# Neighbour maximum of a graph layer: two more gathered neighbours for one row block, narrower first products, ranks by one scan

**Trace summary.** One profiled execution on the slowest core, in us unless ns is written; L12 is line 12 of the kernel. 1 busy time (PEld: TensorE's weight loads), 2 busy tenths in 40 slices (PEclk: granted clock), 3 DMA queues, 4 the chain that ended last, 5 costly groups with the idle time before them and its releaser, 6 DMA issues.

```text
span 1298.0 us, 24404 instructions
## 1 busy us (share of the span) xinstructions
PE 1231.3 (95%) x6928; PEld 707.6 (55%) x6928; DVE 1087.8 (84%) x2096; ACT 956.3 (74%) x1028; POOL 907.5 (70%) x806
## 2 busy tenths in 40 slices
PE   1999999999999999999999999999999985999994
PEld 0444454445444544445444544444445475999994
DVE  7989897989798989898989898989888764556876
ACT  2796978798869886987799688968896652555553
POOL 1678566776777677757775778677758654777665
PEclk9999999999999999999999999999999998999998
DMA  8634333433333424433433343334243495336754
GB/s 232 143 83 130 83 100 77 129 104 94 91 110 105 117 72 116 117 97 79 131 102 91 96 124 91 91 96 123 59 112 121 120 168 114 92 98 175 205 167 147
DMA packets 181187, 149.35 MB, mean 115 GB/s; under 512 B 85218, under 2 KB 159332, under 8 KB 181092
## 3 DMA queue, kind: packets, MB, share of 16 engines
q1 hardware_dynamic: 146752, 92.16, 28.8%
q0 software_dynamic: 25088, 51.50, 14.0%
q10 hardware_dynamic: 9252, 4.67, 1.3%
HBM read 97.80 MB, written 33.67 MB: 101 GB/s over the span
## 4 chain that ended last, share of the span: by engine, by line
PE 57%; DVE 16%; issue 13%; ACT 4%; SPq 3%; POOL 3%; DMA 2%; DVEq 1%; POOLq 0%; ACTq 0%
PE slot L1286 40%; PE slot L1385 9%; DVE onehot L874 5%; PE rk_ps L1394 4%; DVE agg L884 2%; ACT onehot L623 2%; POOL dispatched L561 2%; DVE shared L776 1%; SPq L464 1%; ACT xs L637 1%; POOL near L550 1%; PE slot L1369 1%; DVE shared L788 1%; DMA xin<-in_x 1%; DVE stats L838 1%
## 5 line engine op out<-in xcount | busy, mean ns | idle before, releaser
L1286 PE MATMUL slot<-onehot,xparts 128*128 128x512 f16 x4352 | 956.2, 380 | 29.9 <-DVE onehot L874 27.8
L550 POOL DMA_INDIRECT near<-feat,nb_row x512 | 595.9, 1164 | 260.5 <-issue 154.9
L1286 PEld LDWEIGHTS slot<-onehot,xparts 128*128 128x128 f16 x4352 | 424.8, 98 | 528.8 <-issue 37.2
L623 ACT ACTIVATE onehot<-onehot,one 128x2048 f16<-128x2048 f16 x190 | 368.8, 1989 | 0.0
L615 ACT ACTIVATE onehot<-rank_t,slot_bias 128x2048 f16<-128x2048 f16 x96 | 186.7, 1992 | 94.7 <-PE slot L1286 94.7
L884 DVE TENSOR_TENSOR agg<-slot,agg 128x512 f32<-128x512 f32 x256 | 174.6, 682 | 61.1 <-PE slot L1286 57.0
L615 ACT ACTIVATE onehot<-shared,slot_bias 128x2048 f16<-128x2048 f16 x94 | 182.7, 1991 | 49.7 <-PE slot L1286 41.1
L599 POOL DMA_INDIRECT pair_rows<-onehot x144 | 154.2, 1071 | 58.1 <-issue 49.8
L561 POOL DMA_INDIRECT dispatched<-pay,pos_i x128 | 152.5, 1191 | 59.6 <-issue 38.1
L1385 PE MATMUL slot<-onehot,xs 128*128 128x128 f32 x1152 | 156.0, 279 | 6.8 <-DVE xs L1098 5.1
L783 DVE TENSOR_TENSOR_SCAN shared<-shared,rk_ps 128x1024 f16<-128x1024 f16 x64 | 146.3, 2286 | 2.2
(11 more groups left out here) (151 smaller groups left out, 791.5 us busy)
## 6 DMA issues: line engine op xcount, KB each, us to landing
adj_in<-in_adj SPq DMA_DIRECT2D x64, 512.0 KB, 4.3
onehot<-dispatched SPq DMA_DIRECT2D x144, 64.5 KB, 1.9
near<-feat,nb_row POOLq DMA_INDIRECT x512, 2.5
near<-pair_rows SPq DMA_DIRECT2D x14, 512.0 KB, 5.0
dispatched<-fill SPq DMA_DIRECT2D x16, 322.5 KB, 9.2
xin<-in_x SPq DMA_DIRECT2D x8, 512.0 KB
feat<-xs SPq DMA_DIRECT2D x8, 512.0 KB, 4.2
shared<-in_L_ffn_w SPq DMA_DIRECT2D x2, 2048.0 KB, 12.8
```

The costliest lines, as they stand in the source:

```text
L550: pool.indirect_dma_start(out=near[:, i, c, :], out_offset=None, in_=feat[:, :], in_offset=bass.IndirectOffsetOnAxis(ap=nb_row[:, h, i, c: ...
L623: last = act.activation(part, part, ACT.Relu, bias=one[:, 0:1], scale=-1.0)
L1286: last = pe.matmul(bank[r][:, :], xparts[:, h, j, part_, :], onehot[:, r, j * CH:(j + 1) * CH], start=(j == 0 and part_ == 0), stop=(j == ...
```

**Timings so far.**

- median of 3 runs: 1302.95 us (1302.51 to 1303.99)
- the profiled execution's own time: 1299.75 us
- its span: 1298.0 us
- PE busy: 1231.3 us (95%)
- DVE busy: 1087.8 us (84%)
- ACT busy: 956.3 us (74%)
- POOL busy: 907.5 us (70%)
- granted TensorE clock: 0.991 of full speed
- PE share of the chain that ended last: 57%

**Reference program.**

```python
mask = A != 0
scores = jnp.where(mask, -jnp.arange(N), -jnp.inf)
vals, idx = jax.lax.top_k(scores, 25)          # the first 25 neighbours
feats = jnp.where((vals > -jnp.inf)[..., None], X[idx], -jnp.inf)
agg = feats.max(axis=2)
agg = jnp.where((degree <= 25)[..., None], jnp.maximum(agg, 0.0), agg)
x = x + relu(concat([X, agg], -1) @ W + b)     # X = layernorm(x)
x = x + moe(layernorm(x))                      # 16 experts, the best two of each token
```

**Patch.** Ranks: the product of membership and count is dropped. Marks of one half are scanned with each mark added twice, once at its own place and once at the next, so that the running sum is rank - 0.5 at a neighbour and another value elsewhere; the searches and one-hots compare with halves. The second operand of the scan is a copy of the marks that ScalarE puts into PSUM (for the first chunk it is read from SBUF).

Gathers: the last row block of each chunk gathers 10 neighbours, the others 8 as before. Slots 0 and 1 then need only 384 of the 512 columns, in the one-hot, in the 16 products and in the maximum. VectorE searches a second time for the last block.

ScalarE: one-hots of five slots instead of six; it also copies the product of slot 0 into the accumulator, which VectorE did. The places in the lists of counting and searching move.

```diff
+    XG = 2
+    XT = CT - 1
+    SHORT = CH - P
-    ACT_SLOTS = (1, 4, 7, 10, 13, 16)
+    ACT_SLOTS = (1, 4, 8, 11, 14)
-    COUNT_AT, FIND_AT, ROWS_AT = (0, 2, 5, 10), (1, 3, 7, 11), 12
+    COUNT_AT, FIND_AT, ROWS_AT = (0, 2, 5, 9), (2, 4, 7, 11), 12
...
+        def drawn(i):
+            return SG + XG if i == XT else SG
+        def columns(s):
+            return SHORT if s < XG else CH
+        def blocks_of(v, s):
+            return v.rearrange("p (j c) -> p j c", c=CH)[:, :, 0:columns(s)]
...
+                for c in range(drawn(i) - SG):
+                    pool.indirect_dma_start(
+                        out=near_x[:, c, :], out_offset=None, in_=feat[:, :],
+                        in_offset=bass.IndirectOffsetOnAxis(ap=nb_row[:, h, CT, c:c + 1].bitcast(u32), axis=0))\
                         .then_inc(s_near[i], 16)
...
-                    act.activation(onehot[:, ring(h, s), part], rank_t[h][:, part], ACT.Abs,
-                                   bias=slot_bias[:, s:s + 1]).then_inc(s_dist, 1)
+                    act.activation(blocks_of(onehot[:, ring(h, s), part], s), blocks_of(rank_t[h][:, part], s), ACT.Abs,
+                                   bias=slot_bias[:, s:s + 1], scale=2.0).then_inc(s_dist, 1)
...
+            def copy_marks(k, i):
+                act.wait_ge(s_member, CT * k + i + 1)
+                act.wait_ge(s_running, CT * k + i)
+                act.activation(marks_ps[:, :], marks[:, i % 2, 2:N + 2], ACT.Copy).then_inc(s_copied, 1)
...
+            def first_max(k, h):
+                act.wait_ge(s_slot, S * k + 1)
+                wait(act, s_fin, k - 1)
+                act.activation(agg[:, h, 0:columns(0)], bank[ring(h, 0)][:, 0:columns(0)], ACT.Copy).then_inc(s_max, 1)
...
-                dve.tensor_scalar(member[:, i, :], adj_in[:, i, :], 0.0, None, ALU.not_equal).then_inc(s_member, 1)
+                dve.tensor_scalar(marks[:, i % 2, 2:N + 2], adj_in[:, i, :], 0.0, 0.5, ALU.not_equal, ALU.mult).then_inc(s_member, 1)
...
-                dve.tensor_tensor_scan(running[:, i, :], member[:, i, :], nought.broadcast_to([P, N]), 0.0, ALU.add, ALU.max)\
+                if not first:
+                    dve.wait_ge(s_copied, CT * (k - 1) + i + 1)
+                dve.tensor_tensor_scan(running[:, i, :], marks[:, i % 2, 1:N + 1],
+                                       marks[:, i % 2, 2:N + 2] if first else marks_ps[:, :], 0.0, ALU.add, ALU.add)\
                     .then_inc(s_running, 1)
...
-            def rank_members(k, i):
-                dve.wait_ge(s_running, CT * k + i + 1)
-                dve.tensor_tensor(member[:, i, :], member[:, i, :], running[:, i, :], ALU.mult).then_inc(s_ranked, 1)
...
-                last = dve.max_index(found[:, i, :], wanted[:, :], member[:, i, :])
-                if i == CT - 1:
+                last = dve.max_index(found[:, i, :], wanted[:, :], running[:, i, :])
+                if i == XT:
+                    last = dve.max_index(found[:, CT, :], wanted_x[:, :], running[:, i, :])
                     last.then_inc(s_top, 1)
...
+                if i == XT:
+                    dve.tensor_tensor(halves[:, 0:XG, :], halves[:, 0:XG, :], near_x[:, :, :], ALU.max).then_inc(s_half, 1)
...
-                dve.tensor_scalar(onehot[:, ring(h, s), :], rank_t[h], float(SG + s + 1), None, ALU.is_equal)\
+                dve.tensor_scalar(blocks_of(onehot[:, ring(h, s), :], s), blocks_of(rank_t[h], s), SG + s + 0.5, None, ALU.is_equal)\
...
                 if s == 0:
-                    wait(dve, s_fin, k - 1)
-                    dve.tensor_copy(agg[:, h, :], bank[ring(h, s)][:, :]).then_inc(s_max, 1)
                     return
                 dve.wait_ge(s_max, S * k + s)
-                dve.tensor_tensor(agg[:, h, :], bank[ring(h, s)][:, :], agg[:, h, :], ALU.max).then_inc(s_max, 1)
+                have = SHORT if s <= XG else CH
+                if s == XG:
+                    dve.tensor_copy(agg[:, h, SHORT:CH], bank[ring(h, s)][:, SHORT:CH])
+                dve.tensor_tensor(agg[:, h, 0:have], bank[ring(h, s)][:, 0:have], agg[:, h, 0:have], ALU.max).then_inc(s_max, 1)
...
                     if prep and s in COUNT_AT:
                         make_member(k + 1, COUNT_AT.index(s))
-                        count_members(k + 1, COUNT_AT.index(s))
                     if prep and s in FIND_AT:
-                        rank_members(k + 1, FIND_AT.index(s))
+                        count_members(k + 1, FIND_AT.index(s))
                         find_members(k + 1, FIND_AT.index(s))
...
-                        last = pe.matmul(bank[r][:, :], xparts[:, h, j, part_, :], onehot[:, r, j * CH:(j + 1) * CH],
+                        last = pe.matmul(bank[r][:, 0:columns(s)], xparts[:, h, j, part_, :], onehot[:, r, j * CH:j * CH + columns(s)],
```

More of the change, by code:

```diff
@@ L57, in build @@
     assert SCALE * np.sqrt(C - 1) < 65504 and HALVES == 2 and SG == 8
-    assert len(ACT_SLOTS) * 2 < S and CT == 4 and ACT_SLOTS[0] < AHEAD < ACT_SLOTS[1]
+    assert XG <= SG // 4 and XG < S and len(ACT_SLOTS) * 2 < S and CT == 4 and ACT_SLOTS[0] < AHEAD < ACT_SLOTS[1]
     BIG = 3.0e38
@@ L99, in build @@
         shared = sb("shared", [P, 4, NB * CH], f16)
-        member = shared[:, 0, :].rearrange("p (t n) -> p t n", t=CT)
-        running = shared[:, 1, :].rearrange("p (t n) -> p t n", t=CT)
-        rank_t = (shared[:, 2, :], sb("rank_t", [P, NB * CH], f16)[:, :])
+        running = shared[:, 0, :].rearrange("p (t n) -> p t n", t=CT)
+        rank_t = (shared[:, 1, :], sb("rank_t", [P, NB * CH], f16)[:, :])
+        marks = shared[:, 2:4, :].rearrange("p r f -> p (r f)")[:, 0:2 * (N + 2)].rearrange("p (r n) -> p r n", r=2)
         wanted = sb("wanted", [P, SG], f16)
-        found = sb("found", [P, CT, SG], u32)
-        valid = sb("valid", [P, CT, SG], f32)
+        wanted_x = sb("wanted_x", [P, SG], f16)
+        found = sb("found", [P, CT + 1, SG], u32)
+        valid = sb("valid", [P, CT + 1, SG], f32)
         floor = sb("floor", [P, 2, CT], f32)
-        nb_row = sb("nb_row", [P, 2, CT, SG], i32)
+        nb_row = sb("nb_row", [P, 2, CT + 1, SG], i32)
         feat_end = sb("feat_end", [P, 1], f32)
         near = sb("near", [P, CT, SG, C], f32)
+        near_x = sb("near_x", [P, XG, C], f32)
         halves = sb("halves", [P, SG // 2, C], f32)
@@ L214, in build @@
         bank = [ctx.enter_context(nc.psum_tensor(f"slot{i}", [P, CH], f32)) for i in range(NRING)]
-        rk_ps = [ctx.enter_context(nc.psum_tensor(f"rk_ps{i}", [P, CH], f32)) for i in range(2)]
+        marks_ps = ctx.enter_context(nc.psum_tensor("marks_ps", [P, N], f32))
+        rk_ps = [marks_ps[:, i * CH:(i + 1) * CH] for i in range(2)]
         fin_ps = ctx.enter_context(nc.psum_tensor("fin_ps", [P, CH], f32))
         y_ps = rk_ps
-        nought = rk_ps[0][:, 0:1]
         s_w = sem("weights_loaded")
@@ L228, in build @@
         s_member = sem("member_done")
+        s_copied = sem("marks_copied")
         s_running = sem("running_count_done")
-        s_ranked = sem("ranks_done")
-        s_nought = sem("nought_ready")
+        s_wanted = sem("wanted_ranks_ready")
         s_top = sem("top_chain")
@@ L330, in gathered @@
         def gathered(b, h):
-            return SG * (2 * b + h + 1)
+            return 2 * b + h + 1
+        def drawn(i):
[4 more added lines that the diff above has]
+            return v.rearrange("p (j c) -> p j c", c=CH)[:, :, 0:columns(s)]
         QUADS = TILES // QT
@@ L340, in build @@
         TURN_AT, LOGITP_AT, LOGITD_AT, PICK_AT, RANKP_AT, RANKD_AT, SEND_AT, MAP_AT = 6, 7, 8, (9, 10), 12, 12, 12, 14
-        N_CONST = 17
+        N_CONST = 18
         LAST = (B - 1) * NB
@@ L385, in turn @@
             def turn(k, h, i):
-                sp.wait_ge(s_ranked, CT * k + i + 1)
+                sp.wait_ge(s_running, CT * k + i + 1)
                 sp.nop(nofuse=True)
@@ L393, in turn @@
                     sp.nop(nofuse=True)
-                sp.dma_start_transpose(rank_t[h].rearrange("p (j c) -> p j c", j=NB)[:, :, i * P:(i + 1) * P], member[:, i, :])\
+                sp.dma_start_transpose(rank_t[h].rearrange("p (j c) -> p j c", j=NB)[:, :, i * P:(i + 1) * P], running[:, i, :])\
                     .then_inc(s_turned[i], 16)
@@ L438, in _ @@
             sp.wait_ge(s_top, NCHUNK)
+            sp.wait_ge(s_running, CT * NCHUNK)
             for i in range(CT):
@@ L527, in _ @@
                                         pattern=[[1, P]], channel_multiplier=-1))
-            iota(slot_bias[:, :], [[-1, S]], -(SG + 1), 0)
+            iota(slot_bias[:, :], [[-2, S]], -(2 * SG + 1), 0)
             iota(wanted[:, :], [[1, SG]], 1, 0)
+            iota(wanted_x[:, :], [[1, SG]], SG + 1, 0)
             done(pool.memset(one[:, :], 1.0))
@@ L552, in gather @@
                         in_offset=bass.IndirectOffsetOnAxis(ap=nb_row[:, h, i, c:c + 1].bitcast(u32), axis=0))\
+                        .then_inc(s_near[i], 16)
+                for c in range(drawn(i) - SG):
```

(59 more changed lines are left out.)

**Predicted.** TensorE was taken to bound the kernel from the first product on. From 1303 us, 28 for narrow products and 2 at the start came off, 3 for late gathers went on: 1276 us, range 1268 to 1289.

**Effect.** About level: a run takes 0.14% less time than it did.

| | before | after |
|---|---|---|
| median | 1303.66 us (20 runs) | 1302.13 us (20 runs, 1299.26 to 1304.86) |
| ratio after / before | | 0.9986, 95% interval 0.9979 to 0.9992 |
| the profiled execution's own time | 1299.75 us | 1301.42 us |
| its span | 1298.0 us | 1299.6 us |
| PE busy | 1231.3 us | 1207.4 us |

A change within 0.2%. TensorE has 24 us less to do and stands 25.5 us longer. A batch is the mean distance of GpSimd's restarts for the rows of an odd chunk, over the six from the second batch to the eighth: after, (956.23 - 196.55) / 6 = 126.6 us.

What follows compares the result with a forecast made beforehand.

Steps and rivals of the forecast that it cites:

- GpSimd just in time: GpSimd's gathers and scatters over a whole batch: with four more gathers they would still keep up with TensorE's period of 123.3 us.
- nearly a tie: GpSimd's batch of eighty-four gathers and scatters at 1.48 us each, 124 us, against TensorE's period of 123.3 us.
- some 122 us: GpSimd's expected work per batch, below 124 us because fewer rank products on VectorE would lengthen its gathers.
- The lateness: End of odd chunks: last gather group a little late, VectorE waits, low parts follow; cost about 3 us in all.
- The 28 us of the narrow products: Slots 0 and 1 at 384 columns: 1.77 us less TensorE time in each of 16 chunks, 28 us.
- VectorE's load hardly changes: VectorE per chunk: four rank products and a copy go, a one-hot and a second search come; no time charged.
- The start: Before the first product at 27.85 us: four rank products of 681 ns leave VectorE's chain, saving 2 us.
- Gathers beside VectorE: Gathers running beside VectorE's f16 one-hots and rank products are the long ones; fewer rank products would shorten GpSimd's work.

**Why the prediction was wrong.**

Forecast were 1276 us and a gain of 2%; measured were 1302 us, a ratio of 0.9986.

**The main cause.** The narrow products gained, and what was put in to pay for them gave more back. On two chips, on each of which before took 1299.5 us: the new ranks and ScalarE's new work alone, all products full and eight gathers everywhere, took 1293.6 us; with narrow products but no extra gathers, second search or merging it took 1277.0; with those too, the whole change, 1297.7 by its ratio. So -6, -17, +21. The largest piece of the 21 is the two extra gathers of the odd chunks: without them the kernel took 1286.9 us, 11 less. Without those of the even chunks it took 1299.2, no less. The odd ones sit at the end of a loop: the rows of an odd chunk, 50 DMA issues of GpSimd in order (71.7 us), the landing (2.5), VectorE's reduction and low parts, which are the second of the two f16 parts of the features (3.4), and from the next even chunk's first product to the next odd chunk's rows (49.0): 126.6 us. This loop set the batch: through the low parts its late end reached TensorE, whose saving of 3.4 us a batch became 3.5 us of waiting.

**The step that failed: "GpSimd just in time".** The prediction held GpSimd's work in a whole batch (84 issues, 124 us) against TensorE's period (123.3 us), called it nearly a tie, and then put it at "some 122 us". The size was right: the batch of 126.6 us less the wait of 5.2 for rows is 121.4. But that is a throughput sum; what counted was the latency from one odd chunk's rows to its last reduction. GpSimd did have room, it waited 5 us a batch for rows, but ahead of the loop's start, where room is worth nothing. How much room the loop had is read at TensorE, between the end of the low parts and the first product of the next even chunk. Before:

```profile
395.41 0.94 POOL L550 DMA_INDIRECT near<-feat,nb_row  x1 [0.30 <-issue]
398.17 0.68 DVE L819 TENSOR_TENSOR halves<-near 128x512 f32<-128x512 f32 x1
399.62 1.22 DVE L858 TENSOR_TENSOR xparts<-xs,xparts 128x1024 f16<-128x1024 f32 x1
401.69 7.08 PE L1286 MATMUL slot<-onehot,xparts 128*128 128x512 f16 x32 [0.28 <-ACT onehot L623]
408.61 0.60 PE L1295 MATMUL fin_ps<-ident,xs 128*128 128x128 f32 x4
```

The last gather landed at about 397.9 (the profile page has 2.5 us from issue to landing), 0.3 us ahead of VectorE's reduction. The low parts ended at 400.84, and the first product of the even chunk, sixteen products of 0.216 us ahead of 408.61, began at 405.15: 4.3 us of room. With narrow products and none of the added work:

```profile
391.45 1.22 DVE L901 TENSOR_TENSOR xparts<-xs,xparts 128x1024 f16<-128x1024 f32 x1
387.03 9.67 PE L1331 MATMUL slot<-onehot,xparts 128*128 128x512 f16 x48
396.54 0.60 PE L1340 MATMUL fin_ps<-ident,xs 128*128 128x128 f32 x4
```

The entry of 48 is two full slots and the first narrow one. Here the low parts ended at 392.67 and that product, sixteen narrow ones (2.60 us) ahead of 396.54, began at 393.94: 1.3 us of room, 0.2 of it the handing over that remains even where TensorE waits (400.44 to 400.67 with the change). Two gathers add 2.8 us to the loop, the merging of their rows 0.5, the second search 1.3. An estimate from these: the batch of that run less its room, 123.66 - 1.1, and 4.6 more make 127.2 us, against 126.6 measured. The reading of the rows before did not go to these places.

**The lateness was seen, its price mis-sized.** The prediction named the very place (the last group a little late, the low parts behind it) and gave it 3 us in all. VectorE waits 3.06 us there and TensorE up to 1.8 us in six of the seven passages from an odd chunk to the next even one, 11.0 us in all. With the low parts moved one slot ahead, and nothing else, the kernel took 1288.5 us, 9 less than the change.

**The 28 us of the narrow products.** The price of one narrow slot was right: 0.85 us saved against 0.88. But it was taken as won in full, on the premise that TensorE bounds the kernel since it hardly waits (1.7 us in 740). The chain of the kernel before ran through its slot products for only 47.3% of 322 to 450 us; the others followed it closely. Without any of the added work the narrow products brought 17 us, since TensorE comes to the transposes of the normalised rows before ScalarE has them: 0.85 us a batch there, and 4.3 us in the last chunk against 1.7 with full products. In the batches VectorE's scaling factors come late to ScalarE; in the last chunk VectorE waited 5.25 us for GpSimd's scatters to land. Behind those 4.3 us of standing the granted clock was 0.50 of full speed (1.2 of 2.4 GHz) from 990 to 995 us, and the next 32 products took 9.08 us where they take 7.07 at 1.00: another 2.0 us. That the lists' fixed places were in step with the old period was not tested by moving them.

**"VectorE's load hardly changes."** True of the sum (busy 1087.8 to 1078.5 us), but the second search lies at the end of the preparation, just ahead of the rows of the next chunk, inside the loop. Taking it away, with the low parts already ahead, brought some 4 us (0.9911 to 0.9885, intervals overlapping).

**The start.** The first product came 2.2 us sooner, as forecast; then TensorE stood 1.9 us for ScalarE's one-hot of slot 4, as the slots before it had become shorter. With all products full it started as early, at 25.67 us, and did not wait there.

**Gathers beside VectorE.** They did get a little shorter, 1.151 us on average against 1.168 (120 to 860 us). Single ones show it: the gather at 386.36 us, beside a one-hot from 386.77 to 387.99, took 1.74 us and ended at 388.10; those before and behind it took 0.94. In the trace of the change from 60 to 1060 us, the 160 gathers that overlap a one-hot of VectorE by over 0.3 us took 1.57 us on average, the 332 that overlap none 0.95. The Trainium skill, page "SBUF — State Buffer", section "SBUF: two separate sides", says that while VectorE runs an operation in a two-port mode GpSimd is locked out of the ports that they share and cannot write descriptors; the trace agrees in kind, though no row of it names the mode. It was too little to matter beside two whole issues.

What stays open: how the rest of the 21 us divides between the second search, the merging of the extra rows and the places in ScalarE's and VectorE's lists, for the estimate above adds them up without having tried them singly; with the odd chunks' extra gathers gone a batch still took 124.55 us against 123.66 with none of the added work.

**What to carry to other kernels.**

When work is moved from a saturated engine to one with idle time, follow the chain from what releases the new work to the first instruction that needs its result, and read the slack at that consumer; idle time elsewhere in the period does not help. Read it in the period that you hope for: here it was 4.3 us before the change, and 1.3 once TensorE had become faster. An engine that has waited for nothing so far hides how closely its suppliers follow: after making it faster, expect each of them to be its next wait, and price the gain by the tightest of these slacks. And look at what stands behind a late wait in an in-order list: here moving one 1.2 us instruction from behind it to ahead of it was worth 9 us.

**What the runs showed of the hardware.**

The scan costs the same with its second operand a whole row in PSUM as with one broadcast element (2.273 us against 2.286, 1024 elements), so the rank product that it replaced was saved in full on VectorE. ScalarE's copy of 1024 f16 marks into PSUM took 1.03 us. A product of 384 columns kept its price by columns: in the chain a slot of sixteen took 2.61 us against 3.47, although each still loads 128 x 128 weights (98 ns).

A gather that meets a VectorE one-hot is held until just behind its end: of the 160 gathers of the change that overlap one, 150 took over 1.25 us, and of these 54 ended 0.11 to 0.13 us and 92 ended 0.80 to 0.83 us behind the one-hot, none in between; the other four ended ahead of it. After TensorE had stood 4.3 us in the last chunk, its granted clock fell to 0.50 for the next products; in the run with full products, where it stood 1.7 us at that place, the clock stayed at 1.00.
